# Reordering VectorE's, ScalarE's, GpSimd's and TensorE's turns in a fused two-attention and mixture-of-experts kernel

## The chip, the cores and the metric

The kernel runs on one core of a Trainium2 chip, in one launch. The time is the device time of that core in microseconds (us). Lower is better.

## The reference

64 sequences of 64 tokens of width 128, all float32. Two layers with residuals, cut to their core:

```
x = x + xattn(_layernorm(x), ctx)      # 16 heads of 64, one shared k and v head, softmax, @ Wo,
                                       # plus silu(gate) * h @ Wff2, with [h, gate] = xn @ Wff1 (4 chunks of 128 each)
x = x + ffn(_layernorm(x))
# ffn: hn = layernorm(x); 16 heads of 8: q, k, v, softmax, @ wo, added to x
#      hn2 = layernorm(x); idx = argmax(hn2 @ gate_w + gate_b) of 8 experts
#      x + bias/relu MLP (128 -> 512 -> 128) of expert idx, token by token
```

## The kernel before, in words

The 4096 tokens are 8 groups of 512 (four tiles of 128 rows, two sequences each). The program is ten steps. Step g does the first attention ("attn1", with the gated feed-forward) of group g and the second attention ("attn2") of group g-1, so step 0 (`first`) has attn1 alone, steps 1 to 7 have both, step 8 has attn2 alone, step 9 only routes. Step 7 is the last with attn1 and prepares no next group. After that 39 blocks of 128 sorted rows go through their experts.

Each engine has its own instruction stream, written out by hand, and waits on semaphores; an instruction that waits holds all behind it on its engine. Within a step the head (transposes, 8 query products, projections) is followed by four turns p = 0..3, one per tile, and a tail. In a turn:

- TensorE (PE) makes `scores1` of the next tile, `fg{p}` and `fh{p}` (gate and h halves of feed-forward chunk p, three matmuls of 512 columns each), transposes the second probabilities (`turn_probs("2")`), makes `scores2` of the next tile, `values1(p-1)`, `values2(p)` and transposes the first probabilities (`turn_probs("1")`).
- VectorE (DVE) does `scores1_in` (L896 max, L897 difference), `scores2_in` (L891, L892), `sums1` (L903 sum, L904 inverse), `gate_times` (L941: tanh plus one, times the gate bank in PSUM) and `out2` (L933 inverse, L934 product, both read the bank `o2`).
- ScalarE (ACT) does `tanh` (L703 tanh of `fg`, L704 copy of `fh`), `exp1` (L709), `exp2` (L714), the copies `copy_out` (L671, to pT) and `out1` (L677, to oT).
- GpSimd (POOL) does `normalise` (L550, probabilities times the inverse sums), `gated` (L557), `spread` (L543) and the scatter of routed rows (L561).

Everything that PE hands over except the two score buffers goes through four shared PSUM banks in rotation, in the fixed order of `psum_uses`. `claim` makes PE wait until the bank's use four places earlier was read. In steps 1 to 7 the order of a turn p > 0 is fg, fh, T2a, T2b, o1a, o1b, o2, T1a, T1b, so that `o1a` of turn p takes the bank of `fg{p}` (freed by `gate_times(p)`), and `fh{p+1}` takes the bank of `o2{p}` (freed by `out2(p)`). In turn 0 (fg, fh, v2, V, T2a, T2b, o2, T1a, T1b) `T2a0` takes the bank of `fg0`. In step 0, without attn2, `T1a{p}` takes the bank of `fg{p}` from turn 1 on.

The tail on PE: `w_part(s, chunks)` sums the output y of attn1 in PSUM: chunks 0 to 3 are feed-forward ones, chunks 4 to 11 head products with `oT` and `wo_s`. `values1(3)` stands between chunks 3 and 4. The output projection of attn2 is the bank `P` (in step 0 a single product into the bank `B`). Then the next group's transposes X and C, chunks 8 to 11, and G (transposed `rows_out`, after `h2_ready`). ACT's L801 copies y when it is full, and the next step begins with its transpose Y.

Of the kernel before, what the change touches and what calls it, by code (L numbers as in the profile page):

```python
# [23 lines left out]
TILES = 4  # L24
# [9 lines left out]
FC = FF // P  # L34
# [103 lines left out]
def build(nc, x, ctx_in, wq1, wk1, wv1, wo1, wff1, wff2, wq2, wk2, wv2, wo2, vectors, bv, bo, gate_w,  # L138
# [11 lines left out]
    with es:  # L150
# [341 lines left out]
        def _(pool):  # L492
# [84 lines left out]
            def body(s):  # L577
# [17 lines left out]
                    inverse_root("next", 2 * TILES, next_var_ready, 2, next_rstd_ready)  # L595
                for p in range(TILES):
                    if s.attn1:
                        if p == 0:
                            normalise(s, 0)
                        gated(s, p)  # L600
                    if s.attn1 and s.attn2 and p + 2 < TILES:
                        pool.wait_ge(score2_full, s.item2(p) + 1)
                        spread(s, p + 2)
                    if s.attn2 and not s.attn1 and p + 1 < TILES:
                        if p:
                            pool.wait_ge(score2_full, s.item2(p - 1) + 1)
                        spread(s, p + 1)
                    if s.route:
                        if p == 0:
                            pool.wait_ge(positions_ready, s.g - 1)  # L610
                            pool.wait_ge(rest_sum, s.g - 1)
                        scatter(s, p)
                    if s.attn1 and p + 1 < TILES:
                        normalise(s, p + 1)
# [40 lines left out]
        def _(act):  # L655
# [89 lines left out]
            def body(s):  # L745
# [22 lines left out]
                for p in range(TILES):  # L768
                    if s.attn1:
                        tanh(s, p)  # L770
                        if p == 0:
                            if s.attn2:
                                exp2(s, 0)
                                values2_in(s)
                            keys1_in(s, "V", v1)
                        if s.attn2:
                            copy_out("2", pT2, s, p)
                        if p + 1 < TILES:
                            exp1(s, p + 1)
                        if p:  # L780
                            out1(s, p - 1)
                        copy_out("1", pT1, s, p)
                        if s.attn2 and p + 1 < TILES:
                            exp2(s, p + 1)
                    else:
                        exp2(s, p)
                        if p:
                            copy_out("2", turned2(s, p - 1), s, p - 1)
# [49 lines left out]
        def _(dve):  # L838
# [156 lines left out]
            def body(s):  # L995
# [31 lines left out]
                if s.attn1:  # L1027
                    scores1_in(s, 0)
                    if s.attn2:
                        scores2_in(s, 0)  # L1030
                    sums1(s, 0)
                    gate_times(s, 0)
                for p in range(TILES):
                    if s.attn1:
                        if p + 1 < TILES:
                            scores1_in(s, p + 1)
                        if p:
                            gate_times(s, p)
                        elif s.attn2:
                            out2(s, 0)  # L1040
                        if s.attn2 and p + 1 < TILES:
                            scores2_in(s, p + 1)
                        if s.attn2 and p:
                            out2(s, p)
                        if p + 1 < TILES:
                            sums1(s, p + 1)
# [93 lines left out]
        def _(pe):  # L1140
# [167 lines left out]
            def body(s):  # L1308
# [83 lines left out]
                if s.attn1:  # L1392
# [6 lines left out]
                    pe.wait_ge(gated_ready, s.item1(TILES))  # L1399
                    w_part(s, range(2, FC))  # L1400
                    values1(s, TILES - 1)
                    for c in range(2):
                        wait_read(pe, s, f"o1{'ab'[c]}{TILES - 1}")
                    w_part(s, range(FC, FC + 2))
                else:
                    values2(s, TILES - 1)
                if s.attn2:
# [6 lines left out]
                    pe.wait_ge(bv_ready, 1)  # L1414
                    done(s, "B", mm(claim(s, "B")[:, 0:P], bv_wide[:], wo2_s[:]))
                if s.attn1:
                    w_part(s, range(FC + 2, FC + 4))
                if s.prepare:
                    pe.wait_ge(next_rows, 2 * s.g + 4)
                    done(s, "X", turn(claim(s, "X"), xh))  # L1420
# [85 lines left out]
```

## Time and profile before

| | |
|---|---|
| median of 3 runs | 656.57 us (654.37 to 658.0) |
| profiled execution, its own time | 657.68 us |
| its span, first to last instruction | 655.6 us |
| PE busy | 554.2 us, 85% of the span |
| VectorE busy | 451.4 us, 69% |
| ScalarE busy | 378.1 us, 58% |
| GpSimd busy | 313.7 us, 48% |
| mean granted TensorE clock | 0.959 of full |

The whole-span shares mix ten steps of attention with routing and experts, so the rows below are taken from single steps. A bracket at a row's end tells how long the engine had been idle before it and what ended that.

### The profile page before, as it was taken

What the parts mean: (1) busy time and instruction counts of PE and PEld (TensorE: products, weight loads), DVE (VectorE), ACT (ScalarE), POOL (GpSimd) and SP (SyncE); (2) the same over time, 40 slices, a digit from 0 to 9 for tenths busy, and PEclk for the clock granted to TensorE, in tenths of its full rate; (3) what the DMA queues carried; (4) which work ended last, traced back from release to release, by engine and by line L of the source; (5) the groups of instructions that cost most, each with busy time, mean ns of one, the idle gap of its engine ahead of it and who ended that gap; (6) DMA issues with size and microseconds to landing.
All of it is one profiled execution on the core that took longest, in us unless ns stands there. A gap on an engine that the chain in (4) does not pass through costs nothing. (4 is left out here: it accounts for less than half of the span.)

```text
span 655.6 us, 18566 instructions
## 1 busy us (share of the span) xinstructions
PE 554.2 (85%) x7401; PEld 430.0 (66%) x7401; DVE 451.4 (69%) x1136; ACT 378.1 (58%) x624; POOL 313.7 (48%) x312
## 2 busy tenths in 40 slices
PE   2798889998999899989988998999798674299994
PEld 1666666766676567756766676666666453299994
DVE  5582697589667957894689469936983654477773
ACT  3573567466746664666557556755762140288881
POOL 6261543356445535452635363525462711267774
PEclk9999999999999999999999999999999776599998
DMA  9580000000000000000000000040000490233330
GB/s 218 116 249 1 2 2 2 1 2 18 18 1 3 18 17 1 11 11 17 2 11 18 9 1 12 18 141 13 11 18 10 120 224 13 69 89 98 99 100 21
DMA packets 25545, 29.64 MB, mean 45 GB/s; under 512 B 5743, under 2 KB 21108, under 8 KB 25472
## 3 DMA queue, kind: packets, MB, share of 16 engines
q1 hardware_dynamic: 22688, 22.26, 13.2%
q0 software_dynamic: 2784, 6.32, 2.9%
q8 instruction: 56, 0.92, 0.6%
q14 instruction: 17, 0.14, 0.1%
HBM read 16.86 MB, written 12.16 MB: 44 GB/s over the span
## 5 line engine op out<-in xcount | busy, mean ns | idle before, releaser
L502 POOL TENSOR_TENSOR rstd_rows<-var_rows,minus_half 128x8 f32<-128x8 f32 (+1 forms) x16 | 21.5, 1343 | 133.9 <-DVE var_rows L859 95.3
L671 ACT COPY pT<-shared 128x512 f32<-128x512 f32 x128 | 69.0, 592 | 22.9 <-PE shared L1206 22.9
L1156 PE MATMUL score<-oT,wo_s 64*128 64x256 f32 x512 | 61.5, 385 | 10.1 <-ACT oT L677 10.1
L1156 PEld LDWEIGHTS score<-oT,wo_s 64*128 64x128 f32 x512 | 48.9, 187 | 22.7 <-ACT oT L677 17.0
L550 POOL TENSOR_TENSOR prob_even<-prob_even,inv 128x1024 f32<-128x1024 f32 x16 | 30.4, 1901 | 69.6 <-DVE inv L904 69.6
L933 DVE RECIPROCAL stage<-shared 128x128 f32<-128x128 f32 x32 | 30.6, 957 | 37.2 <-PE shared L1156 37.0
L550 POOL TENSOR_TENSOR stage<-stage,inv 128x1024 f32<-128x1024 f32 x16 | 30.3, 1896 | 49.6 <-DVE inv L904 49.6
L736 ACT COPY qT<-shared 128x512 f32<-128x512 f32 x64 | 37.6, 587 | 20.2 <-PE shared L1156 16.0
L557 POOL TENSOR_TENSOR ffT<-ffT,tanh_g 128x512 f32<-128x512 f32 x32 | 40.9, 1278 | 16.9 <-DVE tanh_g L941 16.9
L1206 PE MATMUL shared<-ident,prob 128*128 128x128 f32 x240 | 31.8, 275 | 20.0 <-ACT prob L714 11.0
L677 ACT COPY oT<-shared 128x512 f32<-128x512 f32 x64 | 34.3, 589 | 23.2 <-PE shared L1156 23.2
L896 DVE TENSOR_REDUCE max<-score 128x16 f32<-128x1024 f32 x32 | 38.1, 1191 | 9.9 <-PE score L1156 9.9
L714 ACT ACTIVATE prob<-prob 128x1024 f32<-128x1024 f32 x30 | 31.9, 1064 | 21.9 <-DVE prob L892 21.9
L1156 PE MATMUL shared<-pT,v 64*64 64x512 f32 x256 | 34.8, 613 | 11.5 <-DVE tanh_g L941 11.5
L644 POOL DMA_INDIRECT out_x<-qT,token_i x39 | 38.9, 997 | 11.3 <-issue 11.3
L1206 PEld LDWEIGHTS shared<-ident,prob 128*128 128x128 f32 x240 | 26.8, 141 | 26.1 <-ACT prob L714 24.2
L891 DVE TENSOR_REDUCE max<-score 128x16 f32<-128x1024 f32 x32 | 38.9, 1217 | 3.0 <-PE score L1156 3.0
L561 POOL DMA_INDIRECT sorted_in<-rows_out,position_i x32 | 33.0, 1030 | 15.5 <-DVE position_i L967 9.9
L1156 PE MATMUL score<-k1T,qT 64*64 64x64 f32 x2048 | 37.7, 223 | 0.0
L892 DVE TENSOR_TENSOR prob<-score,max 128x1024 f32<-128x1024 f32 x30 | 36.7, 1224 | 1.0
L1156 PEld LDWEIGHTS score<-k1T,qT 64*64 64x64 f32 x2048 | 33.2, 136 | 6.2 <-issue 5.4
L1156 PE MATMUL score<-stage,q2X 64*128 64x256 f32 x256 | 36.7, 407 | 0.4 <-DVE q2X L976 0.4
(190 smaller groups left out, 1473.2 us busy)
## 6 DMA issues: line engine op xcount, KB each, us to landing
sorted_in<-filling SPq DMA_DIRECT2D x8, 642.5 KB, 12.0
qT<-sorted_in SPq DMA_DIRECT2D x39, 128.5 KB
expert_all<-in_experts SPq DMA_DIRECT2D x2, 2312.0 KB, 10.5
wo_s<-in_wo SPq DMA_DIRECT2D x2, 512.0 KB, 9.4
out_x<-qT,token_i POOLq DMA_INDIRECT x39
x_s<-in_x SPq DMA_DIRECT2D x2, 256.0 KB, 4.5
expert_all<-in_ctx SPq DMA_DIRECT2D x2, 256.0 KB, 5.0
stage<-in_wq SPq DMA_DIRECT2D x1, 512.0 KB, 4.7
```

Source lines behind the costliest of these rows:

```text
L550: nc.gpsimd.tensor_tensor(prob[:], prob[:], inv1[:, p % 2, :, None].to_broadcast([P, HEADS, SEQ]), ALU.mult).then_inc(prob1_ready, 1)
L557: nc.gpsimd.tensor_tensor(ffT[:, p, :], ffT[:, p, :], tanh_g[:], ALU.mult).then_inc(gated_ready, 1)
L561: nc.gpsimd.indirect_dma_start(out=sorted_in, out_offset=bass.IndirectOffsetOnAxis(ap=position_i[:, t:t + 1], axis=0), in_=rows_out[:, t, ...
L644: nc.gpsimd.indirect_dma_start(out=out, out_offset=bass.IndirectOffsetOnAxis(ap=token_i[:, slot, a:a + 1], axis=0), in_=y_rows[slot][:, a, ...
L671: free(s, name, nc.scalar.copy(to[:, half * HP // 2:(half + 1) * HP // 2, :], take(s, name)[:].rearrange("p (h t) -> p h t", h=HP // 2)))
L677: free(s, f"o1{'ab'[c]}{p}", nc.scalar.copy(oT[:, c, :, p * SEQ:(p + 1) * SEQ], bank[:].rearrange("p (h i) -> p h i", h=HP)))
L736: free(s, f"Q{h}", nc.scalar.copy(qT[:, h, :], take(s, f"Q{h}")[:]))
L891: step(nc.vector.reduce_max(mx, score[:], AX_X))
L892: nc.vector.tensor_tensor(prob[:], score[:], mx[:, :, None].to_broadcast([P, HEADS, SEQ]), ALU.subtract).then_inc(free_sem, 1)
L896: step(nc.vector.reduce_max(mx, score[:], AX_X))
L1156: return nc.tensor.matmul(to, lhsT, rhs, start=start, stop=stop)
L1206: last = nc.tensor.transpose(bank[:, h * P:(h + 1) * P], prob[:, at:at + 2, :], ident[:])
```

## The change

Four moves of code, with no instruction added or removed:

- VectorE: `gate_times(p)` comes ahead of `scores1_in(p + 1)` in turns 1 and 2 and ahead of `sums1(0)` in turn 0; `out2(0)` comes behind `scores2_in(1)`, where `out2` of later turns stood already. This holds in step 0 as well.
- ScalarE: `out1(p - 1)` comes ahead of `exp1(p + 1)`.
- GpSimd: `gated(0)` comes ahead of `normalise(0)`.
- PE: the projection `P` (in step 0 `B`) comes directly behind `values1(3)`; chunks 4 to 7 of `w_part` with their wait for `out1(3)` follow it. Before, chunks 4 and 5 stood between the two.

```
@@ gpsimd
                 for p in range(TILES):
                     if s.attn1:
+                        gated(s, p)
                         if p == 0:
                             normalise(s, 0)
-                        gated(s, p)
@@ scalar
+                        if p:
+                            out1(s, p - 1)
                         if p + 1 < TILES:
                             exp1(s, p + 1)
-                        if p:
-                            out1(s, p - 1)
                         copy_out("1", pT1, s, p)
@@ vector
                     if s.attn2:
                         scores2_in(s, 0)
+                    gate_times(s, 0)
                     sums1(s, 0)
-                    gate_times(s, 0)
                 for p in range(TILES):
                     if s.attn1:
+                        if p:
+                            gate_times(s, p)
                         if p + 1 < TILES:
                             scores1_in(s, p + 1)
-                        if p:
-                            gate_times(s, p)
-                        elif s.attn2:
-                            out2(s, 0)
                         if s.attn2 and p + 1 < TILES:
                             scores2_in(s, p + 1)
-                        if s.attn2 and p:
+                        if s.attn2:
                             out2(s, p)
                         if p + 1 < TILES:
                             sums1(s, p + 1)
@@ tensor
                     values1(s, TILES - 1)
-                    for c in range(2):
-                        wait_read(pe, s, f"o1{'ab'[c]}{TILES - 1}")
-                    w_part(s, range(FC, FC + 2))
                 else:
                     values2(s, TILES - 1)
@@
                 if s.attn1:
-                    w_part(s, range(FC + 2, FC + 4))
+                    for c in range(2):
+                        wait_read(pe, s, f"o1{'ab'[c]}{TILES - 1}")
+                    w_part(s, range(FC, FC + 4))
```

VectorE in a step with both attentions, from `scores2_in(0)` on, before:

```order
L903 TENSOR_REDUCE sum1<-prob1_even 128x16
L904 RECIPROCAL inv1<-sum1 128x16
L941 SCALAR_TENSOR_TENSOR tanh_g<-tanh_g,shared0 128x512
L896 TENSOR_REDUCE max1<-score1 128x16
L897 TENSOR_TENSOR stage<-score1,max1 128x2x8x64
L933 RECIPROCAL stage<-shared2 128x128
L934 TENSOR_TENSOR stage<-shared2,stage 128x128
L891 TENSOR_REDUCE max2<-score2 128x16
L892 TENSOR_TENSOR prob2<-score2,max2 128x1024
L903 TENSOR_REDUCE sum1<-stage 128x16
L904 RECIPROCAL inv1<-sum1 128x16
L896 TENSOR_REDUCE max1<-score1 128x16
```

and of the change, from the same place on:

```order
L941 SCALAR_TENSOR_TENSOR tanh_g<-tanh_g,shared0 128x512
L903 TENSOR_REDUCE sum1<-prob1_even 128x16
L904 RECIPROCAL inv1<-sum1 128x16
L896 TENSOR_REDUCE max1<-score1 128x16
L897 TENSOR_TENSOR stage<-score1,max1 128x2x8x64
L891 TENSOR_REDUCE max2<-score2 128x16
L892 TENSOR_TENSOR prob2<-score2,max2 128x1024
L933 RECIPROCAL stage<-shared2 128x128
L934 TENSOR_TENSOR stage<-shared2,stage 128x128
L903 TENSOR_REDUCE sum1<-stage 128x16
L904 RECIPROCAL inv1<-sum1 128x16
L941 SCALAR_TENSOR_TENSOR tanh_g<-tanh_g,shared1 128x512
```

The gate moved ahead of the sum, `out2(0)` (L933, L934) behind the second attention's difference, and the gate of turn 1 from behind L897 to ahead of L896.

VectorE in step 0, where attn2's instructions are missing between them, turns 0 and 1 before:

```order
L903 TENSOR_REDUCE sum<-prob_even 128x16
L904 RECIPROCAL inv<-sum 128x16
L941 SCALAR_TENSOR_TENSOR tanh_g<-tanh_g,shared 128x512
L896 TENSOR_REDUCE max<-score 128x16
L897 TENSOR_TENSOR stage<-score,max 128x2x8x64
L903 TENSOR_REDUCE sum<-stage 128x16
L904 RECIPROCAL inv<-sum 128x16
L896 TENSOR_REDUCE max<-score 128x16
L897 TENSOR_TENSOR prob_even<-score,max 128x2x8x64
L941 SCALAR_TENSOR_TENSOR tanh_g<-tanh_g,shared 128x512
```

and of the change:

```order
L941 SCALAR_TENSOR_TENSOR tanh_g<-tanh_g,shared 128x512
L903 TENSOR_REDUCE sum<-prob_even 128x16
L904 RECIPROCAL inv<-sum 128x16
L896 TENSOR_REDUCE max<-score 128x16
L897 TENSOR_TENSOR stage<-score,max 128x2x8x64
L903 TENSOR_REDUCE sum<-stage 128x16
L904 RECIPROCAL inv<-sum 128x16
L941 SCALAR_TENSOR_TENSOR tanh_g<-tanh_g,shared 128x512
L896 TENSOR_REDUCE max<-score 128x16
L897 TENSOR_TENSOR prob_even<-score,max 128x2x8x64
```

Between the inverse of turn 1's sum and its gate no other instruction stands any more.

PE's tail in a middle step, from chunks 2 and 3 on, before:

```order
L1156 MATMUL score<-ffT,wff_s 128x256 x4
L1156 MATMUL shared<-pT,v 64x512 x4
L1156 MATMUL score<-oT,wo_s 128x256 x8
L1156 MATMUL shared<-wo_s,stage 128x128 x4
L1156 MATMUL score<-oT,wo_s 128x256 x8
L1152 MATMUL shared<-ident,xh 128x128 x4
L1152 MATMUL shared<-ident,ch 128x128 x4
L1156 MATMUL score<-oT,wo_s 128x256 x16
```

and of the change:

```order
L1154 MATMUL score<-ffT,wff_s 128x256 x4
L1154 MATMUL shared<-pT,v 64x512 x4
L1154 MATMUL shared<-wo_s,stage 128x128 x4
L1154 MATMUL score<-oT,wo_s 128x256 x16
L1150 MATMUL shared<-ident,xh 128x128 x4
L1150 MATMUL shared<-ident,ch 128x128 x4
```

The projection (`wo_s,stage`) moved ahead of the first eight head products (`oT,wo_s`), which now stand in one run of 16.

## Rows read from the trace of the kernel before

**Rows 1.** Stretches by step: us, busy of each engine, clock, DMA share, GB/s

```profile
core 0: us, PE busy (x) PEld busy (x) DVE busy (x) ACT busy (x) POOL busy (x), PEclk, DMA share, GB/s
253.00:317.00 64.00, 58.33 (x846) 43.28 (x844) 47.87 (x110) 39.69 (x69) 31.23 (x25) 1.00 0.03 10
507.00:568.00 61.00, 31.32 (x364) 22.92 (x363) 33.90 (x96) 14.86 (x23) 20.63 (x20) 0.69 0.46 105
```

**Rows 2.** Timeline of VectorE, turns of step 4: start us, us, instruction

```profile
272.71 1.21 DVE L896 TENSOR_REDUCE max<-score 128x16 f32<-128x1024 f32 x1
...
276.15 0.96 DVE L933 RECIPROCAL stage<-shared 128x128 f32<-128x128 f32 x1 [0.97 <-PE shared L1156]
...
277.35 1.21 DVE L891 TENSOR_REDUCE max<-score 128x16 f32<-128x1024 f32 x1
...
281.15 1.16 DVE L896 TENSOR_REDUCE max<-score 128x16 f32<-128x1024 f32 x1
...
295.65 0.29 DVE L934 TENSOR_TENSOR stage<-shared,stage 128x128 f32<-128x128 f32 x1
```

**Rows 3.** Timeline of PE and ACT, turns of step 4

```profile
276.71 1.07 ACT L671 COPY pT<-shared 128x512 f32<-128x512 f32 x2 [0.44 <-PE shared L1206]
...
278.71 0.39 PE L1156 MATMUL shared<-xnT_hi,wff_lo 128*128 128x512 f32 x1
...
279.86 1.06 ACT L714 ACTIVATE prob<-prob 128x1024 f32<-128x1024 f32 x1 [2.07 <-DVE prob L892]
280.82 0.58 ACT L703 ACTIVATE tanh_g<-shared 128x512 f32<-128x512 f32 x1
280.97 1.09 PE L1206 MATMUL shared<-ident,prob 128*128 128x128 f32 x8 [1.17 <-ACT prob L714]
284.42 1.09 PE L1156 MATMUL shared<-pT,v 64*64 64x512 f32 x8 [1.30 <-DVE tanh_g L941]
...
296.15 0.39 PE L1156 MATMUL shared<-xnT_hi,wff_hi 128*128 128x512 f32 x1
```

**Rows 4.** Timeline of PE and VectorE, tail of step 4

```profile
302.71 0.29 DVE L934 TENSOR_TENSOR stage<-shared,stage 128x128 f32<-128x128 f32 x1
...
304.33 1.09 PE L1156 MATMUL shared<-pT,v 64*64 64x512 f32 x8
306.69 2.00 PE L1156 MATMUL score<-oT,wo_s 64*128 64x256 f32 x16 [1.27 <-ACT oT L677]
308.62 1.16 PE L1156 MATMUL shared<-wo_s,stage 128*128 128x128 f32 x8
309.70 2.00 PE L1156 MATMUL score<-oT,wo_s 64*128 64x256 f32 x16
```

**Rows 5.** VectorE by line and shape, step 4: busy us, mean ns | idle before

```profile
L1083 DVE TENSOR_SCALAR rows_out<-rows_out 128x4 f32<-128x4 f32 x1 | 1.3, 1252 | 0.0
```

**Rows 6.** Timeline of all engines, step 7's end

```profile
504.14 1.27 POOL L626 TENSOR_TENSOR rows_out<-x,z 128x512 f32<-128x512 f32 x1
504.19 2.07 DVE L872 TENSOR_SCALAR rows_out<-z,mv_rows,rstd_rows 128x128 f32<-128x128 f32 x4 [1.17 <-POOL rstd_rows L502]
506.18 0.16 DVE L1083 TENSOR_SCALAR rows_out<-rows_out 128x4 f32<-128x4 f32 x1
...
506.32 0.66 PE L1152 MATMUL shared<-ident,rows_out 128*128 128x128 f32 x4 [0.17 <-DVE rows_out L872]
```

**Rows 7.** Timeline of all engines, turns of step 0

```profile
28.45 1.90 POOL L550 TENSOR_TENSOR prob_even<-prob_even,inv 128x1024 f32<-128x1024 f32 x1 [8.09 <-DVE inv L904]
30.40 1.09 PE L1206 MATMUL shared<-ident,prob_even 128*128 128x128 f32 x8 [3.45 <-POOL prob_even L550]
31.42 1.68 PE L1156 MATMUL score<-k1T,qT 64*64 64x64 f32 x64
...
33.84 1.16 DVE L896 TENSOR_REDUCE max<-score 128x16 f32<-128x1024 f32 x1
34.77 0.60 ACT L703 ACTIVATE tanh_g<-shared 128x512 f32<-128x512 f32 x1 [1.43 <-PE shared L1156]
...
46.44 1.09 PE L1206 MATMUL shared<-ident,stage 128*128 128x128 f32 x8 [0.37 <-POOL stage L550]
```

More of the change, by code:

```diff
@@ L597, in body @@
                     if s.attn1:
+                        gated(s, p)
                         if p == 0:
                             normalise(s, 0)
-                        gated(s, p)
                     if s.attn1 and s.attn2 and p + 2 < TILES:
@@ L777, in body @@
                             copy_out("2", pT2, s, p)
+                        if p:
+                            out1(s, p - 1)
                         if p + 1 < TILES:
                             exp1(s, p + 1)
-                        if p:
-                            out1(s, p - 1)
                         copy_out("1", pT1, s, p)
@@ L1030, in body @@
                         scores2_in(s, 0)
+                    gate_times(s, 0)
                     sums1(s, 0)
-                    gate_times(s, 0)
                 for p in range(TILES):
                     if s.attn1:
+                        if p:
+                            gate_times(s, p)
                         if p + 1 < TILES:
                             scores1_in(s, p + 1)
[L1037 to L1040, printed above, removed]
                         if s.attn2 and p + 1 < TILES:
                             scores2_in(s, p + 1)
-                        if s.attn2 and p:
+                        if s.attn2:
                             out2(s, p)
@@ L1401, in body @@
                     values1(s, TILES - 1)
-                    for c in range(2):
-                        wait_read(pe, s, f"o1{'ab'[c]}{TILES - 1}")
-                    w_part(s, range(FC, FC + 2))
                 else:
@@ L1416, in body @@
                 if s.attn1:
-                    w_part(s, range(FC + 2, FC + 4))
+                    for c in range(2):
+                        wait_read(pe, s, f"o1{'ab'[c]}{TILES - 1}")
+                    w_part(s, range(FC, FC + 4))
                 if s.prepare:
```

## The prediction

> **What bounds the kernel now.** I read the stretches by step first. In a middle step PE is busy 58.3 of 64.0 us at the full clock (2.4 GHz) and VectorE 47.9 of 64.0 [rows 1], so PE leads, but it is not alone. The second view is VectorE's timeline inside the turns: from the first difference of turn 0 at 272.71 us to the end of out2(2) at 295.94 us the only idle time is the 0.97 us ahead of out2(0) [rows 2]. Within the turns VectorE therefore sets the pace. The third view, PE's timeline, shows what this does to PE: it waits 1.17 us for exp2(1) and 1.30 us for gate(1) in turn 1, then catches up, and reaches fh3 at 296.15, only 0.21 us after out2(2) freed its bank [rows 2, 3]. The fourth is PE's tail, where head products wait 1.27 us for the copies of values1(3) while the ready projection stands behind them [rows 4].
>
> So two waits lie on the path of each step: VectorE's 0.97 us and PE's 1.27 us. The other waits of PE in turn 1 are only effects of VectorE's pace.
>
> **Edit 1, VectorE's order in steps 1 to 7.** No instruction's cost changes. Gate and sum of turn 0 swap places; both inputs are ready, and scores1_in(1) still starts at 272.71. It ends its two instructions at about 275.15; scores2_in(1) follows at once and takes 2.4 us, to 277.55. Then out2(0) needs 1.20 us (276.15 to 277.35 in [rows 2]), to 278.8, with its matmuls long ended. So the 0.97 us is gone, and each later instruction is 0.97 us earlier if none finds a new wait. Three places could hold one:
>
> - fh1 takes the bank that out2(0) frees. That is now at 278.8; PE comes to fh1 at about 278.94, when the third matmul of fg1, begun at 278.71, lets it go [rows 3]. Hidden, with 0.1 us to spare.
> - gate(1) now stands ahead of the difference, behind sums1(1), so VectorE is there at 281.15 - 0.97 = 280.15 us. It needs tanh1. ACT ends its copy at 277.78 and has exp2(1)'s input at 277.6, so exp2(1) runs from 277.8 instead of 279.86, to 278.8. tanh1 then needs fg1, complete at 279.10; with 0.1 us of signalling and its 0.58 us it ends at 279.8 [rows 3]. Hidden, with 0.3 us to spare. In turns 2 and 3 the same reckoning gives 0.7 us.
> - exp1(p+1) now waits for values1(p-1), through out1. With gate(1) done at 280.8 and the second transposes at 279.7 instead of 280.97, values1(0) starts at about 281.65 instead of 284.42, out1(0) ends at 283.85 and exp1(2) at 284.9; its sum is due on VectorE at 286.8. Hidden by 1.9 us.
>
> out2(2) then ends at 295.94 - 0.97 = 294.97. PE, no longer held in turn 1, is at fh3 before that, waits for it, and starts at 295.05, with 0.08 us for the signal. Against 296.15 this is **1.10 us** per step, from a wait of 0.97 and a slack of 0.21 less the signal. From fh3 on PE runs through to the tail, so it arrives there 1.10 us earlier. Bounds for this term: 0, if another engine holds the turn, and 1.5 us, PE's own waits of 1.17 and 1.30 less what it now waits at fh3.
>
> **Edit 2, POOL.** normalise(0) starts 0.6 us later behind sums1(0); it ends at 274.8 and its transposes begin at 276.0. Nothing. The scatters issued by POOL and its spreads stay in their places.
>
> **Edit 3, PE's tail.** The projection costs 309.70 - 308.62 = 1.08 us. Directly behind values1(3) it fills the 1.27 us gap, and the products that follow stay bound to the copies: **1.08 us** less per step [rows 4]. Its input, out2(3), ended at 303.0. The SyncE queue is not touched. Bounds: 0 to 1.08.
>
> **Edit 4, what the tail brings elsewhere.** The second residual z now starts about 4.3 us earlier (3.2 by order, 1.1 by the turns), so POOL reaches its add L626 near 310.7, when VectorE is about to split the next xnT, at about 310.9. The rows show what such a meeting costs: L1083 takes 1252 ns in step 4, where L626 runs beside it, and 0.16 us in step 7, where it doesn't [rows 5, 6]; L872, four of them, takes 2.07 us beside L626 there. If the split waits for all of L626 (1.27 us), rows_out is ready at about 314.3 and PE wants it at 314.15. I take a loss of **0.13 us** in steps 1 to 6; bounds 0 and 1.2. In step 7 there is no split, and PE's wait of 0.17 us for rows_out goes [rows 6]: a gain of 0.17.
>
> The Trainium skill, in "SBUF — State Buffer", section on the ports, says that VectorE and GpSimd share a port pair as an exclusive lock, and that the one that starts second stands still for the whole instruction of the other. The trace's 1252 against 160 ns agrees. By that rule alone, with L626 first by 0.2 us, the term would be the 0.13 us taken; without it, nothing.
>
> **Edit 5, step 0.** Here the order speaks against the change. VectorE has no second attention to fill its time, so gate(0) waits for tanh0 and the sum follows it: normalise(0) starts 0.95 us later than 28.45 and the transposes at 31.35 instead of 30.40. tanh1 moves from 34.77 to 35.7 and ends at 36.3. gate(1) is now ahead of the difference, which starts at 37.0 instead of 33.84, 3.15 us late, though its scores are there [rows 7]. From there exp1(2), copy, tanh2, gate(2), the next difference follow one another with nothing between; with the copy of turn 1 pushed behind the late exponential the lateness is 3.5 us at the last transposes (46.44 becomes 49.95). The moved product into B is the only gain, about 0.35 us (one of P's four products at least, 0.27). **Loss 3.15 us**; bounds 0.95 (nothing but the first shift) and 7.
>
> **Sum.** Steps 1 to 6: 6 x (1.10 + 1.08 - 0.13) = 12.3. Step 7: 1.10 + 1.08 + 0.17 = 2.35. Step 0: -3.15. Together 11.5 us. The profiled execution took 657.7 us, so 646.2; it lies 1.1 us above the median of the runs shown, 656.6, so I forecast **645.1 us**. Steps 8 and 9 and the experts only start earlier.
>
> **Rivals.**
> 1. The turns give nothing: gate(1) comes 0.3 us short of its cover, a handover or a stretched instruction eats it, and PE is held as before. Then 6 x 0.95 + 1.25 - 3.15 = 3.8 us, 652.8. For it: covers of 0.1 and 0.3 us are thin. Against: VectorE's idle time is real work moved over, and a shortfall costs only itself.
> 2. Step 0 loses nothing to speak of, because ScalarE and PE have idle time there that I priced as chained: 11.5 + 2.2 = 13.7 (only the first 0.95 stays), 642.9.
> 3. Clock in step 0. After its 3.45 us wait PE runs scores1 in 1.68 us, at the low level (1.2 GHz), where a middle one takes 1.16 [rows 7]. The wait becomes 4.4 us and three more of about 1 us follow. If PE stays low through turns 2 and 3, some 8.5 us of its work times 0.45 is 3.8 us: 648.9. The Trainium skill, "TensorE: Matmul & The Clock Gate", section on oscillation, says that waits for data put the clock down again each time; the trace shows one such fall in step 0.
> 4. Slower: tanh(p) is late in every turn of every step, as in step 0. One mechanism: gate ahead of the difference holds VectorE until ACT has done exp2 and tanh. It decides once it costs (11.5 + 3.3) / 7 = 2.1 us a step; if it costs 3 us a step, 645.1 + 21 = 666. The cover of 0.3 us at turn 1 and 0.7 behind speaks against it.
>
> **How the numbers follow.** My case 0.58 (643.5 to 647 by itself), rival 1 0.14, rival 2 0.12, rival 3 0.10, rival 4 0.04, and 0.02 for no change. Step 8 runs at a mean clock of 0.69 [rows 1], and where it falls can shift by 1 to 2 us either way; this and the 3.6 us spread of the runs shown widen each case. Range 640.5 to 652. A measurement of this kernel tells 0.5%, 3.3 us, from no change: faster 0.89, same 0.07, slower 0.04.
>
> **What would show it.** In the profile after: no wait ahead of L933 in turn 0 and one of PE ahead of fh, for L934; values1(0) without a wait for L941; PE's gap behind values1(3) filled; steps 1 to 6 shorter by 2.05 us each; step 0 longer by 3.15 us. If VectorE waits for tanh (L703) in steps 1 to 7 by more than 0.3 us, edit 1 was mis-sized; if rows_out (L872) holds PE's G by more than 0.5 us, edit 4 was.

## The result and the profile after

| | before | after |
|---|---|---|
| median, us | 657.2 (654.37 to 658.0, 4 runs) | 639.96 (639.26 to 640.32, 4 runs) |
| profiled execution, its own time | 657.68 | 640.09 |
| its span | 655.6 | 637.9 |
| mean granted clock | 0.959 | 0.961 |

The ratio of the times is 0.9744, with an interval of 0.9712 to 0.9775. The change is faster by 17.2 us; I had forecast 11.5 us, and the time lies 0.5 us below my range. Both profiled executions, 17.6 us apart, can be cut at the copy of y (L801) that ends each step. Step 0 is also counted from its first L896 (VectorE's first maximum of scores, at 23.25 us before and 22.98 after), so that the loads ahead of it don't count:

| stretch | before | after | measured | forecast |
|---|---|---|---|---|
| start to the first copy of y | 62.34 | 66.08 | +3.74 | +3.15 |
| of it, from the first L896 on | 39.09 | 43.10 | +4.01 | |
| one of steps 1 to 6 | 63.57 | 60.88 | -2.69 | -2.05 |
| step 7 | 62.64 | 59.65 | -2.99 | -2.35 |
| last copy of y to the second residual of step 8 | 40.25 | 37.10 | -3.15 | 0 |
| from there to the first expert block | 23.45 | 23.41 | 0 | 0 |
| the expert blocks to the end | 85.71 | 86.59 | +0.9 | 0 |

The attention steps alone give 6 x 2.69 + 2.99 = 19.1 us, less 3.7 in step 0. Step 8, whose instructions the change does not touch, gave 3.15 more in this pair of executions.

The stretch of step 5, which answers to the middle step of [rows 1] (an exact period here, a 64 us window there), and the stretch of step 8:

```profile
core 0: us, PE busy (x) PEld busy (x) DVE busy (x) ACT busy (x) POOL busy (x), PEclk, DMA share, GB/s
248.49:309.37 60.88, 58.13 (x843) 43.28 (x844) 47.01 (x109) 39.14 (x68) 30.81 (x25) 1.00 0.03 11
491.00:548.00 57.00, 28.56 (x368) 20.61 (x366) 33.70 (x96) 13.59 (x23) 20.61 (x20) 0.76 0.45 111
```

PE is now busy 58.1 of 60.9 us: in under 3 us of a step it has nothing under way. VectorE is busy 47.0 of 60.9.

VectorE's timeline in the turns of step 5, which answers to [rows 2]:

```profile
268.39 1.16 DVE L896 TENSOR_REDUCE max<-score 128x16 f32<-128x1024 f32 x1
...
270.72 1.22 DVE L891 TENSOR_REDUCE max<-score 128x16 f32<-128x1024 f32 x1
271.97 1.22 DVE L892 TENSOR_TENSOR prob<-score,max 128x1024 f32<-128x1024 f32 x1
273.11 0.95 DVE L933 RECIPROCAL stage<-shared 128x128 f32<-128x128 f32 x1
...
275.71 0.63 DVE L941 SCALAR_TENSOR_TENSOR tanh_g<-tanh_g,shared 128x512 f32<-128x512 f32 x1
276.26 1.21 DVE L896 TENSOR_REDUCE max<-score 128x16 f32<-128x1024 f32 x1
...
284.18 1.21 DVE L896 TENSOR_REDUCE max<-score 128x16 f32<-128x1024 f32 x1
...
289.93 0.29 DVE L934 TENSOR_TENSOR stage<-shared,stage 128x128 f32<-128x128 f32 x1
295.95 0.96 DVE L933 RECIPROCAL stage<-shared 128x128 f32<-128x128 f32 x1 [3.77 <-PE shared L1154]
```

No bracket stands from 268.39 to the end of out2(2): VectorE never waits inside the turns. A turn takes 284.18 - 276.26 = 7.92 us. In [rows 2] the turn from 272.71 to 281.15, with the 0.97 us wait, took 8.44, and the next one 8.06.

PE and ScalarE in the same turns, which answer to [rows 3]:

```profile
274.65 0.60 ACT L703 ACTIVATE tanh_g<-shared 128x512 f32<-128x512 f32 x1 [0.37 <-PE shared L1154]
...
275.24 1.04 PE L1204 MATMUL shared<-ident,prob 128*128 128x128 f32 x8
276.21 1.13 PE L1154 MATMUL score<-stage,q2X 64*128 64x256 f32 x8
277.27 1.09 PE L1154 MATMUL shared<-pT,v 64*64 64x512 f32 x8
...
290.28 0.50 PE L1154 MATMUL shared<-xnT_hi,wff_hi 128*128 128x512 f32 x1 [1.25 <-DVE stage L934]
```

The waits of 1.17 and 1.30 us in turn 1 are gone. All of PE's lead is handed back in one place: fh3 (290.28) waits 1.25 us for out2(2), as predicted. tanh1 ends at 275.25, 0.46 us before VectorE comes to gate(1): the cover held.

PE, VectorE and GpSimd in the tail of step 5, which answer to [rows 4]:

```profile
298.57 1.09 PE L1154 MATMUL shared<-pT,v 64*64 64x512 f32 x8
299.59 1.16 PE L1154 MATMUL shared<-wo_s,stage 128*128 128x128 f32 x8
300.93 3.72 PE L1154 MATMUL score<-oT,wo_s 64*128 64x256 f32 x32 [0.18 <-ACT oT L677]
...
305.60 3.73 PE L1154 MATMUL score<-oT,wo_s 64*128 64x256 f32 x32
305.78 1.28 POOL L626 TENSOR_TENSOR rows_out<-x,z 128x512 f32<-128x512 f32 x1
...
306.08 1.26 DVE L925 CAST xnT_hi<-xnT 128x512 fp32r<-128x512 f32 x1 [3.03 <-ACT xnT L662]
...
309.01 0.16 DVE L1081 TENSOR_SCALAR rows_out<-rows_out 128x4 f32<-128x4 f32 x1
...
309.26 0.66 PE L1150 MATMUL shared<-ident,rows_out 128*128 128x128 f32 x4
```

The projection fills the gap, 0.18 us of 1.27 is left, and the two runs of 16 head products are one of 32. The add L626 now stretches the split's cast L925 to 1.26 us (0.43 elsewhere) where it had stretched L1083 [rows 5]; L1081 is L1083 of before by its new line number, and takes 0.16 us. G has no wait of PE's for any of it.

All engines but SyncE in turns 0 and 1 of step 0, which answer to [rows 7]:

```profile
27.07 0.69 DVE L941 SCALAR_TENSOR_TENSOR tanh_g<-tanh_g,shared 128x512 f32<-128x512 f32 x1 [1.61 <-ACT tanh_g L703]
...
31.21 1.97 PE L1204 MATMUL shared<-ident,prob_even 128*128 128x128 f32 x8 [4.53 <-POOL prob_even L550]
...
33.10 1.99 PE L1154 MATMUL score<-k1T,qT 64*64 64x64 f32 x64
...
36.42 0.60 ACT L703 ACTIVATE tanh_g<-shared 128x512 f32<-128x512 f32 x1 [2.63 <-PE shared L1154]
...
37.06 0.69 DVE L941 SCALAR_TENSOR_TENSOR tanh_g<-tanh_g,shared 128x512 f32<-128x512 f32 x1 [2.92 <-ACT tanh_g L703]
37.66 1.22 DVE L896 TENSOR_REDUCE max<-score 128x16 f32<-128x1024 f32 x1
...
40.19 1.16 PE L1154 MATMUL score<-k1T,qT 64*64 64x64 f32 x64 [1.12 <-DVE prob_even L897]
...
50.79 1.09 PE L1204 MATMUL shared<-ident,stage 128*128 128x128 f32 x8 [1.38 <-POOL stage L550]
```

gate(1) holds VectorE for 2.92 us, and `scores1_in(2)` (L896, L897; "the difference" for short) begins at 37.66 where it had begun at 33.84 [rows 7], 3.8 us late, and 4.1 counted from the first L896. PE's wait for normalise(0) is 4.53 us; its transposes and scores then run at half clock (1.97 and 1.99 us) and are back at 1.16 us for the scores of the next turn.

### The profile page after: what moved, and what is told of

It is laid out like the page before. It is cut to its first block, busy times and chain, and to the rows that moved or that the text cites. A ratio compares the mean times of both kernels' runs of the same rounds, so it can differ in the third digit from the quotient of the medians.

```text
span 637.9 us, 18566 instructions
## 1 busy us (share of the span) xinstructions
PE 554.1 (87%) x7401; PEld 430.6 (68%) x7401; DVE 446.7 (70%) x1136; ACT 377.3 (59%) x624; POOL 311.2 (49%) x312
## 4 chain that ended last, share of the span: by engine, by line
PE 48%; DVE 36%; issue 5%; ACT 4%; POOL 4%; DMA 1%; POOLq 0%; SPq 0%; DVEq 0%; ACTq 0%
PE score L1154 23%; PE shared L1154 20%; DVE max L896 6%; DVE prob L892 5%; DVE max L891 5%; DVE sum L903 4%; DVE prob_even L897 3%; DVE stage L933 3%; DVE stage L897 3%; PE shared L1204 3%; PE shared L1150 2%; DVE tanh_g L941 2%; ACT oT L677 1%; ACT hnT L662 1%; DVE stage L934 1%
## 5 line engine op out<-in xcount | busy, mean ns | idle before, releaser
L502 POOL TENSOR_TENSOR rstd_rows<-var_rows,minus_half 128x8 f32<-128x8 f32 (+1 forms) x16 | 21.5, 1342 | 122.5 <-DVE var_rows L859 68.8
L671 ACT COPY pT<-shared 128x512 f32<-128x512 f32 x128 | 68.8, 593 | 17.8 <-PE shared L1204 17.6
L1154 PE MATMUL score<-oT,wo_s 64*128 64x256 f32 x512 | 59.3, 382 | 2.1 <-ACT oT L677 2.1
L1154 PEld LDWEIGHTS score<-oT,wo_s 64*128 64x128 f32 x512 | 51.4, 187 | 6.7 <-issue 3.5
L677 ACT COPY oT<-shared 128x512 f32<-128x512 f32 x64 | 34.4, 589 | 31.6 <-PE shared L1154 31.6
L933 DVE RECIPROCAL stage<-shared 128x128 f32<-128x128 f32 x32 | 30.4, 950 | 29.2 <-PE shared L1154 29.2
L896 DVE TENSOR_REDUCE max<-score 128x16 f32<-128x1024 f32 x32 | 38.4, 1201 | 9.5 <-PE score L1154 9.5
L1154 PE MATMUL shared<-xnT_hi,wff_hi 128*128 128x512 f32 x64 | 30.9, 482 | 8.8 <-DVE stage L934 8.8
L892 DVE TENSOR_TENSOR prob<-score,max 128x1024 f32<-128x1024 f32 x30 | 36.7, 1224 | 1.0
```

The lines of the kernel that those rows point to most:

```text
L671: free(s, name, nc.scalar.copy(to[:, half * HP // 2:(half + 1) * HP // 2, :], take(s, name)[:].rearrange("p (h t) -> p h t", h=HP // 2)))
L677: free(s, f"o1{'ab'[c]}{p}", nc.scalar.copy(oT[:, c, :, p * SEQ:(p + 1) * SEQ], bank[:].rearrange("p (h i) -> p h i", h=HP)))
L892: nc.vector.tensor_tensor(prob[:], score[:], mx[:, :, None].to_broadcast([P, HEADS, SEQ]), ALU.subtract).then_inc(free_sem, 1)
L896: step(nc.vector.reduce_max(mx, score[:], AX_X))
L933: step(nc.vector.reciprocal(inv2[:, p % 2], bank[:, P:2 * P]))
L1154: return nc.tensor.matmul(to, lhsT, rhs, start=start, stop=stop)
```

## The experiments

Times are medians; each ratio is to the kernel before, run beside it on the same chip. A period is the mean of steps 2 to 6, from one copy of y to the next, read from the profile. "Step 0" is the time from its first L896 to its copy of y. Four profiles of the kernel before (the first, `e12`, `e13`, `e14`) have 39.09, 39.91, 39.45 and 39.66 us for it and two of the change (the first, `e9`) 43.10 and 43.23, so differences of a few tenths there can't be read from one profile.

**What is behind the extra 0.64 us per step.** My theory: the parts add up, and the terms for turns and tail were too small. Rivals: the parts are worth more together than alone, or ScalarE's and GpSimd's swaps, which I had costed at nothing, bring the rest.

`e1_tail`: PE's tail alone, on the kernel before.

```
-                    for c in range(2):
-                        wait_read(pe, s, f"o1{'ab'[c]}{TILES - 1}")
-                    w_part(s, range(FC, FC + 2))
...
-                    w_part(s, range(FC + 2, FC + 4))
+                    for c in range(2):
+                        wait_read(pe, s, f"o1{'ab'[c]}{TILES - 1}")
+                    w_part(s, range(FC, FC + 4))
```

> Only PE's tail is changed; VectorE, ScalarE and GpSimd keep the old order. Theory A (the parts add up as the two traces' stretches read): from the product after values1(3) to the next group's transpose X a middle step loses 1.29 us, the period of steps 1 to 6 goes from 63.57 to 62.28, step 7 loses about 1.4, step 0 about 0.3; in all 9.5 us, ratio 0.986. Rival B (the projection is worth its own 1.08 us and the port takes 0.13 back): period 62.62, in all 7.5 us. Rival C (the late steps' gain of 3.2 us in step 8 belongs to the change of order): step 8 from the copy of y to the second residual takes 37.1 us as in the changed kernel; if it belongs to chance it is 37 in some runs and 40 in others.

Measured: 647.75 us, 0.9833 (0.9799 to 0.9868); period 62.30, so 1.27 per step. The tail is worth 0.2 more than the 1.08 of the projection's own time.

`e2_turns`: the change without the tail (the same lines put back).

> Only the turns are changed (VectorE, ScalarE, GpSimd); PE's tail is the old one, with its gap of 1.27 us ahead of the first head products. Theory A: period of steps 1 to 6 at 63.57 - 1.39 = 62.18, step 0 longer by 4.0 us; in all 7 x 1.4 - 4.0 = 5.8 us faster. Rival B (1.10 us a step as first reckoned): 7.7 - 4.0 = 3.7 us.

Measured: 651.77 us, 0.9889 (0.9866 to 0.9911); period 62.18, 1.39 per step. 1.27 + 1.39 = 2.66 of 2.69: the parts add up, and the first rival falls.

`e4_vector`: VectorE's order alone, on the kernel before.

```
-                    sums1(s, 0)
                     gate_times(s, 0)
+                    sums1(s, 0)
...
+                        if p:
+                            gate_times(s, p)
                         if p + 1 < TILES:
                             scores1_in(s, p + 1)
-                        if p:
-                            gate_times(s, p)
-                        elif s.attn2:
-                            out2(s, 0)
...
-                        if s.attn2 and p:
+                        if s.attn2:
                             out2(s, p)
```

> VectorE's order alone; ScalarE, GpSimd and PE's tail are the old ones. Theory A (ScalarE's and GpSimd's swaps are hidden): same as with them, 5.8 us faster than before, period of steps 1 to 6 at 62.2. Rival (out1 ahead of exp1 is what lets PE's banks go in time): the period is 0.3 us or more longer than with them, at 62.5 or above, since the copies of o1 wait for the late difference and T1b claims their bank.

Measured: 654.67 us, 0.9945 (0.9924 to 0.9965); period 62.34, 1.24 per step.

`e5_out2_alone`: of VectorE's order only the move of out2(0) behind the second attention's difference.

```
-                        elif s.attn2:
-                            out2(s, 0)
...
-                        if s.attn2 and p:
+                        if s.attn2:
                             out2(s, p)
```

> Of the change only out2(0) behind scores2_in(1); gates, ScalarE, GpSimd and PE's tail are old. Theory A (VectorE's idle 0.97 us plus the 0.1 us of overlap that a wait costs is the whole gain of this edit): period 63.57 - 1.1 = 62.5, step 0 unchanged, in all 7.5 us. Rival B (while gate(1) stands behind the difference, PE comes late to the products and gives part back): period 62.9 or more.

Measured: 649.76 us, 0.9874 (0.9829 to 0.9919); period 62.55, 1.02 per step, and step 0 takes 39.52, within the spread of before. One move of two instructions carries most of the turns' gain and costs nothing in step 0.

`e8_gates_alone`: of VectorE's order only the gates.

```
-                    sums1(s, 0)
                     gate_times(s, 0)
+                    sums1(s, 0)
...
-                        if p + 1 < TILES:
-                            scores1_in(s, p + 1)
                         if p:
                             gate_times(s, p)
-                        elif s.attn2:
+                        if p + 1 < TILES:
+                            scores1_in(s, p + 1)
+                        if s.attn2 and p == 0:
                             out2(s, 0)
```

> Of the change only the gates at the head of VectorE's turns; out2(0) keeps its place ahead of scores2_in(1), and so do ScalarE, GpSimd and PE's tail. Theory A (the gates by themselves save only the short handovers of 0.1 us a turn): period 63.57 - 0.3 = 63.3, step 0 longer by 4.0 to 5.0; 2 to 3 us slower than before in all. Rival B (the gates free PE and that is the main gain of the turns): period 62.9 or less.

Measured: 663.55 us, 1.0091 (1.0059 to 1.0124): slower than before. The period stays 63.57, where I had expected 63.3, and step 0 takes 45.00 instead of 39.09. The wait ahead of out2(0), in VectorE's timeline of a middle step, is still there:

```profile
281.68 0.96 DVE L933 RECIPROCAL stage<-shared 128x128 f32<-128x128 f32 x1 [0.80 <-PE shared L1156]
286.96 0.69 DVE L941 SCALAR_TENSOR_TENSOR tanh_g<-tanh_g,shared 128x512 f32<-128x512 f32 x1 [0.19 <-ACT tanh_g L703]
```

Step 0 loses 5.9 us, and in a middle step the gates help only once out2(0) is out of the way: 62.55 to 62.34, 0.21 per step.

`e6_no_act`: the change without ScalarE's swap (out1 again behind exp1).

```
-                        if p:
-                            out1(s, p - 1)
                         if p + 1 < TILES:
                             exp1(s, p + 1)
+                        if p:
+                            out1(s, p - 1)
```

> The changed kernel with ScalarE's old order, exp1(p+1) ahead of out1(p-1). Theory A (ScalarE's swap gives 0.15 us a step in steps 1 to 7 and takes 1.2 us in step 0): period 61.03, step 0 shorter by 1.2; time equal to the changed one within 0.5 us. Rival (the swap does nothing in steps 1 to 7 and the 0.15 us belongs to GpSimd's pair): period 60.88.

Measured: 644.23 us, 0.9783 (0.9739 to 0.9826); period 61.05, so the swap is worth 0.17 per step. From 62.34 (VectorE alone) to 62.18 (all of the turns) is 0.16, which leaves nothing for GpSimd's pair. The second rival is right for a sixth of a microsecond. In step 0, which takes 44.16 here and 43.10 in the change, the swap gives 1.06, where I had expected it to cost 1.2. ScalarE's timeline there, turn 1:

```profile
41.24 1.06 ACT L709 ACTIVATE prob_even<-prob_even 128x1024 f32<-128x1024 f32 x1 [2.21 <-DVE prob_even L897]
42.20 1.05 ACT L677 COPY oT<-shared 128x512 f32<-128x512 f32 x2
43.14 1.08 ACT L671 COPY pT<-shared 128x512 f32<-128x512 f32 x2
```

ScalarE idles 2.21 us for the late difference and only then does out1 (L677), which pushes the copy back. With the swap out1 is done in the idle time.

`e9_after_again`: the change once more.

> The changed kernel once more, as the measure for the three that follow on the same chip. Theory (step 8 is longer or shorter by chance): the stretch from the last copy of y to the second residual of step 8, 37.1 us in the first profile, differs by over 1 us, while the periods of steps 1 to 6 are again 60.88. Rival (step 8's gain is the change's): it is 37.1 within 0.3.

Measured: 641.29 us beside 658.28, 0.975 (0.9727 to 0.9773); period 60.89, step 8 37.12. The result repeats. Step 8 repeats too, within 0.02 us, which was the sign I had set for the rival and not for chance; more on it below.

`e10_add_first`: the change, with GpSimd's add L626 ahead of its inverse roots for the next group, to move what the add meets on VectorE.

```
-                if s.attn1 and s.g + 2 < groups:
-                    pool.wait_ge(next_rows, 2 * s.g + 4)
-                    inverse_root("next", 2 * TILES, next_var_ready, s.g + 3, next_rstd_ready)
...
+                if s.attn1 and s.g + 2 < groups:
+                    pool.wait_ge(next_rows, 2 * s.g + 4)
+                    inverse_root("next", 2 * TILES, next_var_ready, s.g + 3, next_rstd_ready)
```

> The changed kernel, but GpSimd adds the residual (L626) ahead of the next group's inverse roots, so that the add no longer runs beside VectorE's split of xnT. Theory A (the cast of 1.26 us in the changed kernel, 0.43 us before, stood still for the add, and had a cover of some 1.3 us): the cast is back at 0.43 us and the period stays 60.88. Rival B (the stall is on the path): the period falls by 0.3 or more. Rival C (the cast is slowed by any GpSimd instruction): it stays above 1 us beside the inverse roots.

Measured: 640.87 us, 0.9755 (0.9725 to 0.9786); period 60.89, unchanged. GpSimd and VectorE at the end of a middle step:

```profile
304.67 1.27 POOL L623 TENSOR_TENSOR rows_out<-x,z 128x512 f32<-128x512 f32 x1
305.90 1.64 POOL L502 TENSOR_TENSOR rstd_next<-var_next,minus_half 128x8 f32<-128x8 f32 x1
306.58 0.43 DVE L925 CAST xnT_hi<-xnT 128x512 fp32r<-128x512 f32 x1 [3.03 <-ACT xnT L662]
```

The add (now L623) is over before the cast, and the cast takes 0.43 us, though the inverse root beside it runs on both sides of it. So the collision was real, 0.83 us of VectorE, and it lies off the path.

**What step 0 costs.** Theory: the late gate(1) is the whole loss, and the old order gives it back. Rivals: the clock, or ScalarE's swap.

`e3_step0_old`: the change, with VectorE's and GpSimd's old order in step 0 only; `e15_step0_old_again` is the same kernel again.

```
-                        gated(s, p)
+                        if s.attn2:
+                            gated(s, p)
                         if p == 0:
                             normalise(s, 0)
+                        if not s.attn2:
+                            gated(s, p)
...
-                    gate_times(s, 0)
+                        gate_times(s, 0)
                     sums1(s, 0)
+                    if not s.attn2:
+                        gate_times(s, 0)
...
-                        if p:
+                        if s.attn2 and p:
                             gate_times(s, p)
                         if p + 1 < TILES:
                             scores1_in(s, p + 1)
+                        if p and not s.attn2:
+                            gate_times(s, p)
```

> The changed kernel, but in step 0 VectorE's gates and GpSimd's first pair stand in the old order; steps 1 to 7 are as changed. Theory A (the gate ahead of the difference makes step 0 longer): the first copy of y comes at 62.0 instead of 66.1 us and the kernel takes 640.0 - 4.0 = 636.0. Rival (step 0 is longer for its clock or its loads, not for the order): first copy of y stays at 65 or later, time 639 to 640.

> The changed kernel with VectorE's and GpSimd's step 0 in the old order, a second profile. The first had a pause of 2.60 us in step 8, where both profiles of the changed kernel had none though PE's instructions are the same. Theory (chance): another length or none. Rival (set by the kernel): 2.6 us again. First difference to first copy of y: 40.6 us again, whatever the pause.

Measured: 638.42 us, 0.9682 (0.9654 to 0.9711), and 636.58 for the single later run. Step 0 takes 40.62 and 40.44: 2.5 of the 4.0 us come back, where my theory wanted all four. ScalarE in turn 1 of step 0:

```profile
36.59 0.59 ACT L707 COPY ffT<-shared 128x512 f32<-128x512 f32 x1 [0.23 <-PE shared L1161]
37.62 1.07 ACT L680 COPY oT<-shared 128x512 f32<-128x512 f32 x2 [0.45 <-PE shared L1161]
38.58 1.07 ACT L712 ACTIVATE prob_even<-prob_even 128x1024 f32<-128x1024 f32 x1
```

VectorE's difference is early again, but the exponential (L712) stands behind out1 (L680), which waits for its matmuls.

`e7_step0_all_old`: as e3, and ScalarE's old order in step 0 too.

```
-                        if p:
+                        if p and s.attn2:
                             out1(s, p - 1)
                         if p + 1 < TILES:
                             exp1(s, p + 1)
+                        if p and not s.attn2:
+                            out1(s, p - 1)
```

> The changed kernel with all of step 0 in the old order, ScalarE's copies of o1 too; only PE's tail of step 0 is new. Theory A (out1 ahead of exp1 is what kept step 0 longer by 1.2 us where only the gates were put back, since exp1 waits there behind values1): from the first difference to the first copy of y 38.8 us (43.1 in the changed kernel), and 4.0 us less than the changed kernel on the same chip. Rival: the clock's fall in step 0 took the 1.2 us; then 40 us and 2.7 us less.

Measured: 636.42 us, 0.968 (0.9653 to 0.9707); step 0 takes 39.12, the 39.09 of before. The runs of the change beside it gave 641.29: 4.9 us less by the medians, 4.1 of them in step 0 by the profiles (43.23 in e9). The exponential starts at 36.84 instead of 38.58. The parts of step 0 do not add up: ScalarE's swap costs 1.5 us with the early difference (e3 to e7) and gives 1.06 with the late one (e6). The gates by themselves cost 5.9 (e8); the swap's 1.06 and the moved B's 0.94 (44.04 in e2, 43.10 in the change) bring that down to 4.0. The half clock is in this kernel as well, behind a wait that is no longer than before:

```profile
30.05 1.97 PE L1213 MATMUL shared<-ident,prob_even 128*128 128x128 f32 x8 [3.45 <-POOL prob_even L550]
```

Its scores take 1.99 us too, so the clock is not what differs from the change.

`e11_out2_2_first`: as e7, and out2(2) ahead of the second attention's difference, to take fh3's last wait.

```
+                        if s.attn2 and p == TILES - 2:
+                            out2(s, p)
                         if s.attn2 and p + 1 < TILES:
                             scores2_in(s, p + 1)
-                        if s.attn2:
+                        if s.attn2 and p != TILES - 2:
                             out2(s, p)
```

> As the one with all of step 0 in the old order, and in turn 2 of steps 1 to 7 out2(2) comes ahead of scores2_in(3). Theory A (in turn 3 PE waits 1.25 us at fh3 for the bank that out2(2) frees, and this wait lies on the path): fh3 starts about 1.6 us sooner, the transposes of the second probabilities then wait for the later exp2(3); 0.6 us less a step, 4 us in all. Rival B (VectorE's total sets the turn, and the later difference only moves the wait to the transposes): the period stays at 60.9 or grows by up to 0.5.

Measured: 635.55 us, 0.9658 (0.9629 to 0.9687), the fastest of the study, though its interval overlaps that of e7. The period is 60.70, 0.19 less. VectorE and then PE in turn 2 of a middle step:

```profile
283.28 0.96 DVE L938 RECIPROCAL stage<-shared 128x128 f32<-128x128 f32 x1 [0.71 <-PE shared L1165]
```

```profile
284.78 0.40 PE L1165 MATMUL shared<-xnT_hi,wff_hi 128*128 128x512 f32 x1
...
288.10 1.09 PE L1215 MATMUL shared<-ident,prob 128*128 128x128 f32 x8 [0.73 <-ACT prob L717]
289.51 1.09 PE L1165 MATMUL shared<-pT,v 64*64 64x512 f32 x8 [0.31 <-ACT pT L674]
```

fh3's 1.25 us is gone, and 1.04 us of it comes back as waits for exp2(3) and the copy, since VectorE idles 0.71 us for its early input. I had expected 0.6 us a step; the rival had expected nothing.

**What step 8 gave.** Theory: its 3.15 us are chance, in a stretch in which no instruction was moved. Rival: its earlier start is worth something to it.

`e12_before_again` and `e13_before_third` are the kernel before, unchanged.

> The kernel before, profiled a second time. Its first profile has a pause of PE of 3.47 us inside the sums of step 8's second attention, where no semaphore is waited for, while the filling rows are written. Theory (chance: the pause depends on when PE's instructions are fetched against these transfers): absent, or of another length by over 0.3 us. Rival (a property of this kernel): 3.5 us again, and step 8 from y to second residual 40.2 us.

> The kernel before, profiled a third time; as for the second profile: absent or of another length by theory, 3.5 us again by the rival.

Measured: 654.85 and 658.63 us. Step 8 up to z takes 36.37 and 39.68 us, where the profile of before had 40.25. In that first profile PE stops in the middle of a group of matmuls:

```profile
533.65 0.60 PE L1156 MATMUL shared<-pT,sum_cols 128*32 128x128 f32 x11
...
537.72 0.64 PE L1156 MATMUL shared<-pT,sum_cols 128*32 128x128 f32 x5 [3.47 <-issue]
538.29 1.97 PE L1206 MATMUL shared<-ident,prob_even 128*128 128x128 f32 x8
```

and in that of e12 it does not:

```profile
533.32 0.62 PE L1156 MATMUL shared<-pT,sum_cols 128*32 128x128 f32 x16
...
536.40 1.13 PE L1206 MATMUL shared<-ident,prob_even 128*128 128x128 f32 x8 [2.47 <-ACT prob_even L714]
```

The stop stands mostly in place of a wait that e12 has there anyway: from the start of the group to the next transposes it is 4.64 us in the first profile and 3.08 in e12, 1.56 more. The rest of the 3.9 us goes with a lower clock. e13 has no such stop either, and is long with a lower clock. The stretches of e12 and e13:

```profile
506.94:543.31 36.37, 24.30 (x352) 17.75 (x352) 22.83 (x55) 12.55 (x20) 14.36 (x14) 0.86 0.66 161
506.95:546.63 39.68, 27.07 (x352) 20.04 (x352) 22.75 (x54) 12.75 (x20) 14.35 (x14) 0.78 0.62 147
```

The same kernel spans 3.9 us here, more than the 3.15 at issue. In all 17 profiles the length goes with the granted clock of the stretch: 39.68 to 40.67 us at 0.78 or 0.79, 38.39 and 39.39 at 0.82 and 0.83, 35.78 to 38.57 at 0.86 or 0.87, and 35.35 at 0.90 (`e14`, below). The stop, always ahead of the last five products of this one group, was in e1 (4.04 us), e2 (4.07), e3 (2.60), e5 (2.91), e6 (2.89) and e8 (2.51), and not in e4, e7, e9, e10, e11 and the change; e15, the same kernel as e3, has 0.18. e3 and e15 differ by 3.95 us in this stretch. So a single pair can't settle 3 us here. But whether the change makes the short form more frequent stays open: the change, e9, e7, e10 and e11 all have 37.05 to 37.12 us at 0.86, and the medians of both pairs differ by 17.2 and 17.0 us, where steps 0 to 7 account for 15.4.

`e14_fill_late`: the kernel before, but the transfers that fill the sorted rows held back until step 8 is over.

```
+            engine.wait_ge(h2_ready, groups)
```

> The kernel before, with the writing of the filling rows begun only when step 8's attention is over (SyncE waits for h2_ready). Theory A (the pause comes from these transfers, which keep all 16 queues busy): no pause of PE, step 8 from y to second residual 36.8 to 37.5 us; the experts start about 12 us later, since the blocks wait for the filling. Rival (the pause has another cause): it is there, at the same instruction, with 2.5 to 4 us.

Measured: 670.45 us, one run. The stretches of step 8 up to z and then to the first block:

```profile
506.39:541.74 35.35, 22.99 (x352) 16.61 (x352) 22.74 (x55) 12.54 (x20) 14.35 (x14) 0.90 0.05 16
541.74:581.73 39.99, 4.41 (x16) 3.45 (x17) 11.12 (x45) 3.20 (x4) 6.26 (x7) 0.53 0.60 149
```

With a DMA share of 0.05 (0.66 in e12) step 8 is the shortest of all, without a pause; the blocks then start 40 us behind z instead of 23.45, 16.5 us later where I had expected 12. One run is too few to put the variation down to the transfers: e12 has them and no pause, and e15 has them and is only 0.4 us longer. What causes the pause is not shown.

## Why the prediction missed

The prediction was wrong in size: a middle step gave 2.69 us where I had summed 2.05. The steps that failed are three terms of that sum: the turns (1.10, measured 1.39), the tail (1.08, measured 1.27) and the port (a loss of 0.13, measured 0). Both waits of VectorE and PE went as described.

- **What bounds the kernel**: right in the main. VectorE's single wait and PE's single wait, 2.24 us together, were most of what a middle step gave, and removing them removed the effects in turn 1.
- **Edit 1, turns, 1.10 forecast, 1.39 measured (e2).** This is the term that was mis-sized most. fh3, counted from the copy of y, begins 1.50 us earlier. Of that 0.11 is lost again, as fh3 itself runs longer behind a wait. Moving out2(0) was worth 1.02 (e5), where its wait was 0.97. I had written that no other instruction's cost changes and that gates and ScalarE's swap are hidden. They bring 0.21 and 0.17. Before, a pair L892 and L933 stood 1.26 and 1.17 us apart in turns 1 and 2; with out2(0) moved alone (e5) it is still 1.27 and 1.18, with the gates moved as well (e4) 1.14 in all three. The swap's part lies at gate(2): without it (e6) gate(2) begins 0.25 us after L904 and takes 0.69, with it 0.17 and 0.63. A turn is 7.92 us now instead of 8.06. I had read only the brackets of [rows 2] and not the distance from one start to the next, where such a tenth is to be seen.
- **Edit 3, tail, 1.08 forecast, 1.27 measured (e1).** I had taken the projection's own length as an upper bound. From the start of the head products to X it was 4.94 us before and is 3.65 now. Each of the two blocks of 16 products had taken 1.93 us to the start of what followed, and the one block of 32 takes 3.65, which is 0.21 less.
- **Edit 4, the port, 0.13 loss forecast, 0 measured.** The collision came as priced (cast 1.26 instead of 0.43 us), but it is just covered: VectorE is done with rows_out at 309.17, and G follows PE's own products at 309.26. e10 has rows_out 0.83 us earlier, counted from the copy of y, and its period is the same. The Trainium skill, "SBUF — State Buffer", section "Who interferes with whom", has the engine that starts second stand still for the whole instruction of the other. L925, started 0.3 us into L626, ends 0.28 us after it, which agrees. The cast of e10, started 0.68 us into the power L502, takes its usual 0.43 us, which does not.
- **Edit 5, step 0, 3.15 forecast, 3.7 to 4.0 measured.** Near in size, and gate(1) is late as forecast, the difference 3.8 us late. But the sum hides two errors that cancel: the gates alone cost 5.9, where I had reckoned 3.5, and the moved B and ScalarE's swap give back 0.94 and 1.06, where I had 0.35 and nothing. I had placed the swap in the middle steps only.
- **Step 7**: 2.35 forecast, 2.99 measured, the same 0.64 as the others.
- **Steps 8, 9 and the experts, 0 forecast.** In the profiled pair they gave 2.3 us net. The first profile, e12 and e13 show that step 8 takes 36.4 to 40.3 us in one and the same kernel. I had allowed 1 to 2 us.
- **Rival 3**, the clock: half speed came, but not by the longer wait alone. The kernel with the old step 0 (e7) waits 3.45 us as before and has it too, and it was over by the next turn. In the profile shown ahead of the prediction the transposes behind that wait took 1.09 us and only part of the scores ran slow (1.68 us, where half clock throughout gives 1.99). **Rivals 1, 2 and 4** did not come.

In sum: 7 x 0.64 = 4.5 us more from the steps, 0.6 less from step 0, and 2.3 more behind step 7, together 6.2; 11.5 + 6.2 = 17.7, the difference of the spans. With steps 0 to 7 put right the forecast would have been 641.2 us, inside the range; the last 1.2 us, which took the time below it, lie behind step 7 and are not explained. That step 8 differs so much between executions was not to be seen in one profile.

## What to carry to other kernels

Price a removed wait as its idle time plus what the break in a run of back-to-back instructions costs (about a tenth of a microsecond here), and read waits from the distance between starts and not only from the brackets. A reordering that lets an engine run ahead of its slot in a full step can put it behind a late input in the first or last step, where half of the work is missing: give that step its own order (e7 gave another 4.1 us in step 0). Before a difference in a single pair of profiles is explained, run the unchanged kernel again, and look at the stretch that the change did not touch.

## What the runs showed of the hardware

- **An instruction that follows another without a wait overlaps it.** L933 begins 1.14 us after L892 begins though L892 takes 1.22; after a wait that overlap is lost, so the wait costs about 0.09 us more than its idle time.
- **GpSimd holds VectorE in one pairing and not in another.** Beside the add L626 the cast L925 takes 1.26 us; beside the power L502 it takes 0.43 (e10).
- **PE can stop 2.5 to 4.1 us inside a group with no semaphore in the trace**, always ahead of the same five products of step 8, while rows are written by DMA, in some executions of a kernel (the first profile of before, 3.47 us) and not in others (e12).
- **The clock fell after a wait of PE and rose again by itself.** After 4.53 us of waiting the scores took 1.99 us against 1.16; from 35.9 us on the matmuls of 512 columns are back at 0.39 us. The Trainium skill, "TensorE: Matmul & The Clock Gate", section on oscillation, says that waits for data put the clock down. The fall behind the 4.53 us agrees; through the waits of 0.8 to 1.4 us that followed the clock stayed up.
